# Setup placed in the step plan, expert weights of the second layer composed beside the first experts, and tables of their own for the first and last stages

**Trace summary.** How to read it: one execution, slowest core, us unless ns; L and a number is a source line. 1 busy time by engine, 2 the same in 40 slices (tenths; PEclk the granted TensorE clock), 3 DMA queues, 4 the chain that set the end, 5 groups by cost and what they waited for, 6 DMA issues and landing times.

```text
span 1574.5 us, 21312 instructions
## 1 busy us (share of the span) xinstructions
PE 1409.9 (90%) x7281; PEld 809.8 (51%) x7281; DVE 799.1 (51%) x2101; ACT 794.8 (50%) x1862; POOL 650.9 (41%) x526
## 2 busy tenths in 40 slices
PE   4896767999999999999999999999999999987885
PEld 3564334555555555554555455555555555544442
DVE  4224455455656455744575555655564554444233
ACT  1100213666566555665556465655665556556640
POOL 1001333565445534563446354544455356523320
PEclk9657877999999999999999999999999999999996
DMA  5122000000000000000000000000000000000000
GB/s 158 32 60 68 0 1 0 1 1 1 1 1 1 1 15 0 1 1 14 1 1 1 1 14 1 1 1 15 1 1 1 7 1 1 1 7 1 1 7 7
DMA packets 20388, 16.95 MB, mean 11 GB/s; under 512 B 5861, under 2 KB 16570, under 8 KB 20154
## 3 DMA queue, kind: packets, MB, share of 16 engines
q1 hardware_dynamic: 20282, 15.59, 3.5%
HBM read 13.49 MB, written 2.10 MB: 10 GB/s over the span
## 4 chain that ended last, share of the span: by engine, by line
PE 68%; DVE 15%; ACT 10%; issue 5%; DMA 1%; SPq 0%; POOL 0%; DVEq 0%; ACTq 0%; POOLq 0%
PE psum L1367 9%; PE psum L1382 7%; PE psum L1276 7%; PE psum L1396 6%; PE psum L1331 5%; ACT arena L725 5%; PE psum L1278 5%; PE psum L1277 5%; DVE negmax L1042 4%; PE psum L1423 4%; PE psum L1408 2%; PE psum L1306 2%; PE psum L1272 2%; PE psum L1307 2%; PE psum L1416 2%
## 5 line engine op out<-in xcount | busy, mean ns | idle before, releaser
L597 POOL TENSOR_TENSOR arena<-arena,rden 128x1024 f32<-128x1024 f32 (+3 forms) x256 | 321.2, 1265 | 551.1 <-DVE rden L1048 551.1
L725 ACT ACTIVATE arena<-psum,negmax 128x512 f32<-128x512 f32 (+3 forms) x512 | 264.0, 526 | 229.8 <-DVE negmax L1042 229.7
L605 POOL TENSOR_TENSOR tmp_s<-act_t,vg 128x512 f32<-128x512 f32 x128 | 163.0, 1273 | 317.1 <-DVE vg L1016 316.6
L1042 DVE TENSOR_REDUCE negmax<-psum 128x2 f32<-128x1024 f32 (+3 forms) x256 | 204.9, 821 | 89.9 <-PE psum L1371 88.3
L1367 PE MATMUL psum<-ks,qs 64*128 64x512 f32 (+3 forms) x1024 | 199.6, 479 | 23.3 <-ACT arena L725 22.8
L739 ACT ACTIVATE arena<-psum 128x1024 f32<-128x1024 f32 (+3 forms) x256 | 173.7, 708 | 72.4 <-PE psum L1382 72.2
L1382 PEld LDWEIGHTS psum<-ident,arena 128*128 128x128 f32 x1280 | 143.2, 141 | 80.6 <-issue 60.0
L1382 PE MATMUL psum<-ident,arena 128*128 128x128 f32 x1280 | 180.3, 279 | 4.2 <-DVE arena L1030 1.4
L1396 PE MATMUL psum<-arena 128*64 128x128 f32 (+3 forms) x1024 | 181.5, 455 | 2.2 <-ACT arena L739 2.2
L1016 DVE SCALAR_TENSOR_TENSOR vg<-psum,cols,tmp_u 128x512 f32<-128x512 f32 x128 | 96.1, 750 | 144.7 <-ACT act_t L687 138.4
L607 POOL TENSOR_TENSOR vg<-tmp_s,vg 128x512 f32<-128x512 f32 x128 | 164.8, 1287 | 10.0
(11 more groups left out here) (223 smaller groups left out, 2175.7 us busy)
## 6 DMA issues: line engine op xcount, KB each, us to landing
x<-in_L_attn_input_seq SPq DMA_DIRECT2D x8, 256.0 KB, 3.8
arena<-in_L_ffn_w_out SPq DMA_DIRECT2D x2, 1024.0 KB, 5.4
out_x<-x SPq DMA_DIRECT2D x8, 256.0 KB, 2.3
arena<-in_L_attn_qkv_w SPq DMA_DIRECT2D x1, 1536.0 KB, 8.3
arena<-in_L_ffn_W SPq DMA_DIRECT2D x1, 1024.0 KB, 5.9
wo<-in_L_attn_out_w SPq DMA_DIRECT2D x1, 512.0 KB, 9.6
act_t<-in_L_wmod SPq DMA_DIRECT2D x1, 384.0 KB
vg<-in_L_wmod SPq DMA_DIRECT2D x1, 384.0 KB
```

The source lines that it names most:

```text
L597: done("B", "gP", pool.tensor_tensor(p, p, rden[:, j % 2, i, :].unsqueeze(2).broadcast_to([P, 2, (TILES[i] + 1) * P]), ALU.mult))
L605: done("E", "gs", pool.tensor_tensor(tmp_s[:], act_t[:, m % 2, :], vg[:, m % 2, :], ALU.mult))
L725: done("B", "aex", act.activation(tile_prob(i)[:, a], tile_scores(i)[:, a], ACT.Exp, bias=negmax[at], accum_out=den[at]))
L1042: done("B", "vnm", dve.reduce_max(negmax[:, j % 2, i, :], tile_scores(i), AX_X, negate=True))
```

**Old kernel.**

| what | value |
|---|---|
| time, median of 3 runs (1580.69 to 2218.24) | 1585.49 us |
| time of the profiled execution | 1576.28 us |
| span of the profiled execution | 1574.5 us |
| TensorE busy (share of the span) | 1409.9 us (90%) |
| DVE busy | 799.1 us (51%) |
| ACT busy | 794.8 us (50%) |
| POOL busy | 650.9 us (41%) |
| TensorE busy from 400 to 1000 us | 572.75 of 600 us |
| TensorE busy from 1520 us to the end | 32.15 of 56 us |
| granted TensorE clock from 40 to 60, 60 to 80 and 80 to 100 us | 0.60, 0.75, 0.50 |
| granted TensorE clock from 280 to 1520 us | 1.00 |

**Computes.**

```python
# layer 0
x = x + ga * lstm(layernorm(x) * (1 + ca) + sa, w, u, bias)
h = layernorm(x) * (1 + cb) + sb
h1 = einsum('td,ehd->teh', h, W1) + low_rank(A1, B1) + b1
h3 = einsum('td,ehd->teh', h, W3) + low_rank(A3, B3) + b3
y_e = einsum('teh,edh->ted', silu(h1) * h3, W2) + low_rank(A2, B2) + b2
x = x + gb * einsum('te,ted->td', gates, y_e)
# layer 1
x = x + ga * attention(layernorm(x) * (1 + ca) + sa, qkv_w, qkv_b, out_w, out_b)
h = layernorm(x) * (1 + cb) + sb
for e in range(8):
    y = y + gates[:, e:e+1] * ((h @ w_in[e].T) @ w_out[e].T)
x = x + gb * y
```

**Change tried.** Every raw weight gets memory of its own, partly in buffers that are not yet in use; only the raw matrices of the second layer's experts still wait for others to be used up. The loads follow in a new order: the first batch and one modulation matrix first, the attention weights after W1, W3 and W2. The setup becomes a stage U with a table of places in the step of number -2, beside the first batch's stage D; its items `t` and `y`, which make `wc`, stand at places 193 to 232 and so fall into step -1, beside the first experts. A table may be replaced for one step: stages D, E and F have tables of their own for step -1, D for step -2, B for step 7, C for steps 7 and 8. In the first experts h1 and h3 have different banks, and DVE does the last product of a chunk in one instruction, where POOL takes two. The tables of all steps change by some places too.

```diff
-PE_B = dict(q=7, k=9, S=(14, 21, 29), T=(27, 36, 42), V=(50, 46, 42, 41), o=54)
-ACT_B = dict(q=8, x=(19, 25, 32), T=(28, 37, 43), k=11, attn=50)
-DVE_B = dict(m=(15, 22, 31), r=(20, 28, 36), T=(-999, -999, -999), k=-999)
-POOL_B = dict(n=(16, 24, 36))
...
+B = dict(pitch=24, o_pitch=24,
+         PE=dict(q=8, k=9, S=(14, 22, 29), T=(27, 37, 41), V=(50, 46, 42, 41), o=56),
+         ACT=dict(q=8, x=(18, 27, 32), T=(28, 38, 43), k=12, attn=51),
+         DVE=dict(m=(15, 21, 31), r=(20, 30, 34), T=(None, None, None), k=None),
+         POOL=dict(n=(15, 24, 36)),
+         bank=dict(S=(3, 3, 3), T=(5, 5, 5), q=5, k=3, ap=1))
...
+U = dict(PE=dict(mod=(12, 30), b1=(14, 16, 18, 20), w1=(22, 22, 26, 32), b3=(40, 42, 44, 47),
+                 w3=(61, 64, 68, 72), b2=(86, 86), w2=(90, 94, 98, 102),
+                 t=(193, 195, 201, 205, 209, 213, 221, 225), y=(199, 203, 207, 211, 215, 223, 227, 231)),
...
+E_FIRST = dict(pitch=5,
+               PE=dict(G=0, h3=2, h1=4, w2=16, turn=107),
+               ACT=dict(G=3, t=5, out=123),
+               DVE=dict(u=4, v=6, res=112, g=10),
+               POOL=dict(s=None),
+               bank=dict(h1=(0, 0), h3=(1, 1), G=3, y=2))
...
+SINGLE = {("E", -1): E_FIRST, ("D", -1): D_FIRST, ("F", -1): F_FIRST, ("B", 7): B_LAST, ("C", 7): C_NEXT, ("C", 8): C_LAST, ("D", -2): D_EARLY}
...
+def table(stage, it):
+
+    return SINGLE.get((stage, it), TABLES[stage])
...
+            def e_swiglu(it, m):
+
+                dve.wait_ge(EV["E"]["vv"].sem, (it + OFF["E"]) * NM + m + 1)
+                done("E", "gg", dve.scalar_tensor_tensor(out=vg[:, m % 2, :], in0=act_t[:, m % 2, :], scalar=1.0,
+                                                         in1=vg[:, m % 2, :], op0=ALU.add, op1=ALU.mult))
...
             def e_h1(it, m):
+                if it == -1 and m % 4 == 0:
+                    pe.wait_ge(set_up["w1"], m // 4 + 1)
...
+            def u_wc(it, e):
+
+
+                r, k = raw_c[e // 4], e % 4
+                if k == 0:
+                    claim(it, f"u_y{e // 4}")
+                pe.wait_ge(set_up["t"], e + 1)
+                acc = psum[:, table("U", it)["bank"]["y"][e // 4], :]
+                for f in range(FC):
+                    ins = pe.matmul(acc[:, k * P:(k + 1) * P], r[:, 2048 + (k * FC + f) * P:2048 + (k * FC + f + 1) * P],
+                                    xg[:, e % 2, f * P:(f + 1) * P], start=(f == 0), stop=(f == FC - 1))
...
+            lora_job("w1", raw1, low_a1, W1, B1, A1)
+            lora_job("w3", raw3, low_a3, W3, B3, A3)
...
+            job("qkv", (raw_qkv, qkv_w.rearrange("e h c -> e h c")))
+            job("wo", (wo[:], out_w.rearrange("(j a) d e -> (a d) j e", a=2)))
...
-            for it in range(-1, NB + 2):
+            for it in range(-2, NB + 2):
                 step(it)
```

More of the change, by code:

```diff
@@ new lines @@
+E = dict(pitch=10,
+         PE=dict(G=0, h3=2, h1=6, w2=19, turn=171),
+         ACT=dict(G=0, t=7, out=165),
+         DVE=dict(u=3, v=8, res=173, g=None),
+         POOL=dict(s=8),
+         bank=dict(h1=(0, 0), h3=(0, 0), G=0, y=2))
+F = dict(PE=dict(turn=196, V=(203, 203, 207, 207, 208, 211, 212, 217)),
+         ACT=dict(ln=195),
+         DVE=dict(ln=(179, 2), lo=199),
+         bank=dict(V=(5, 6, 5, 6, 5, 6, 5, 6), turn=7))
+C = dict(pitch=2,
+         PE=dict(res=59, turn=78, logit=80, gt=100, G=168, P=170, out=199),
+         ACT=dict(attn=51, aff=79, exp=88, gh=103, out=185),
+         DVE=dict(res=59, ln=(61, 1), top=79, gates=91, glo=102, P=167, out=200),
+         bank=dict(cG=(6, 6), cy=2, res=7, turn=7, logit=7, gt=7, out=7))
@@ new lines @@
+F_FIRST = dict(PE=dict(turn=193, V=(196, 207, 209, 211, 211, 214, 218, 230)),
+               ACT=dict(ln=197),
+               DVE=dict(ln=(165, 2), lo=190),
+               bank=dict(V=(5, 5, 5, 6, 5, 6, 5, 6), turn=7))
+B_LAST = dict(pitch=24, o_pitch=24,
+              PE=dict(q=8, k=10, S=(14, 21, 29), T=(26, 37, 41), V=(50, 46, 42, 41), o=57),
+              ACT=dict(q=8, x=(18, 26, 32), T=(27, 38, 42), k=12, attn=51),
+              DVE=dict(m=(16, 21, 31), r=(20, 30, 33), T=(None, None, None), k=None),
+              POOL=dict(n=(16, 27, 38)),
+              bank=dict(S=(3, 3, 3), T=(5, 5, 5), q=5, k=3, ap=1))
@@ new lines, in table, with runs, repeats @@
+def table(stage, it):
+    return SINGLE.get((stage, it), TABLES[stage])
+OFF = dict(U=2, D=2, E=1, F=1, B=0, C=-1)
+def runs(stage, it):
+    return it == -2 if stage == "U" else 0 <= it + OFF[stage] < NB
+def repeats(stage, key, t):
+    if stage == "B":
+        return (t["o_pitch"] if key == "o" else t["pitch"]), NP
+    if stage == "E" and key == "G":
+        return 2 * t["pitch"], NE
+    if stage == "E" and key not in ("turn", "out", "res"):
+        return t["pitch"], NM
+    if stage == "C" and key in ("G", "P"):
+        return t["pitch"], NE
+    return 1, 1
@@ new lines, in places, with here @@
+@functools.cache
+def places(engine, stage, key, index, later):
+    found = {}
+    for at in range(-2, NB + 2):
+        if runs(stage, at):
+            t = table(stage, at)
+            first = t[engine][key] if index is None else t[engine][key][index]
+            pitch, count = repeats(stage, key, t)
+            for n in range(count if first is not None else 0):
+                found.setdefault(at * PLACES + first + later + n * pitch, []).append((at, n))
+    return found
+def here(it, p, engine, stage, key, index=None, later=0):
+    return places(engine, stage, key, index, later).get(it * PLACES + p, ())
@@ L135, in step @@
         self.k += 1
[L138 to L154, removed]
 NORM_STEPS = 16
@@ L359, in plan @@
-            for s in range(3):
[L360 to L378, removed]
@@ L379, in plan @@
-            for part in "qk":
[L380 to L405, removed]
@@ L406, in plan @@
-            for k in range(2 * NT):
[L407 to L412, removed]
+            for name, n in SETUP.items():
+                for k in range(n):
+                    for at, _ in here(it, p, "PE", "U", name, k):
+                        if name != "y":
+                            banks.use(at, f"u_{name}{k}", table("U", at)["bank"][name][k], ("U", name, k))
+                        elif k % 4 == 0:
+                            banks.use(at, f"u_y{k // 4}", table("U", at)["bank"]["y"][k // 4], ("U", "y", k // 4))
@@ new lines, in plan @@
+            for s in range(3):
+                for at, j in here(it, p, "PE", "B", "S", s):
+                    for a in range(2):
+                        banks.use(at, f"S{j}_{s}_{a}", table("B", at)["bank"]["S"][s] + a,
+                                  ("B", "aex", 8 * j + 2 * BURSTS[s][-1] + a), BESIDE if a == 0 else None)
+            for at, j in here(it, p, "PE", "B", "V", NT - 1):
+                banks.use(at, f"o{j}", PO, ("B", "ao", j))
+            for s in range(3):
+                for at, j in here(it, p, "PE", "B", "T", s):
+                    for a in range(2):
+                        banks.use(at, f"turn{j}_{s}_{a}", table("B", at)["bank"]["T"][s] + a,
+                                  ("B", f"T{BURSTS[s][-1]}", j), BESIDE if a == 0 else None)
@@ new lines, in plan @@
+            for at, e in here(it, p, "PE", "E", "G"):
+                if e == 0:
+                    banks.use(at, "y", table("E", at)["bank"]["y"], ("E", "ays", 0), ("E", "pw2", NM - 1))
+                banks.use(at, f"G{e}", table("E", at)["bank"]["G"], ("E", "aG", e))
+            for at, m in here(it, p, "PE", "E", "h3"):
+                banks.use(at, f"h3_{m}", table("E", at)["bank"]["h3"][m % 2], ("E", "vu", m))
+            for at, m in here(it, p, "PE", "E", "h1"):
+                banks.use(at, f"h1_{m}", table("E", at)["bank"]["h1"][m % 2], ("E", "vv", m))
@@ new lines, in plan @@
+            for at, _ in here(it, p, "PE", "E", "turn"):
+                banks.use(at, "e_turn", table("E", at)["bank"]["h1"][0], ("E", "vx", 0))
+            for part in "qk":
+                for at, j in here(it, p, "PE", "B", part):
+                    banks.use(at, f"{part}{j}", table("B", at)["bank"][part],
+                              ("B", "aq" if part == "q" else "kk", j))
+            for name, event, k in (("res", "vx", 0), ("turn", "ah", 0), ("logit", "vlc", 0), ("gt", "vgl", 0)):
+                for at, _ in here(it, p, "PE", "C", name):
+                    banks.use(at, f"c_{name}", table("C", at)["bank"][name], ("C", event, k))
@@ new lines, in plan @@
+            for at, e in here(it, p, "PE", "C", "G"):
+                banks.use(at, f"cG{e}", table("C", at)["bank"]["cG"][e % 2], ("C", "vxg", e))
+            for at, e in here(it, p, "PE", "C", "P"):
+                if e == 0:
+                    banks.use(at, "c_y", table("C", at)["bank"]["cy"], ("C", "ays", 1), ("C", "py1", NE - 1))
+            for at, _ in here(it, p, "PE", "C", "out"):
+                banks.use(at, "c_out", table("C", at)["bank"]["out"], ("C", "vx", 1))
```

(106 more changed lines are left out.)

807 lines of the change are left out of this document (341 added, 466 removed).

**Predicted.** TensorE was taken to bound the start and the middle, at the start computing weights at a low granted clock or waiting in the first expert stage. 29 - 10 + 4 + 24 + 3 = 50 us, from 1585 to 1535, range 1510 to 1560.

**Effect.** Run time went down by 4.9%.

The changed kernel takes 1505.09 us (median of 4 runs, 1502.39 to 1507.49) beside 1584.56 us of the kernel before: a ratio of 0.9506, 95% interval 0.9473 to 0.9538. One execution of the kernel before, of 2218.24 us, was a disturbed one: it counts in the median and is left out of the ratio. The spans of the two profiled executions, 1574.5 and 1505.6 us, lie 68.9 us apart, somewhat less than the 79.5 us between the medians.

The account below looks back on a forecast made before the run.

Parts of the forecast that it names:

- two largest terms: Before and in the first experts' stage: composing moved out of setup, 29 - 10 us; two banks and one DVE instruction, 24 us.
- the middle of the kernel: Attention steps between start and end: expected to keep its time, TensorE being busy for 572.75 of 600 us.
- the chunk: First experts' stage: two banks and one DVE instruction take 1.5 us from each of 16 chunks, 24 us; tail unchanged.
- the end: Last stage: its tables may bring 3 us.
- the first weights: Setup: loading W1 ahead of the attention weights takes perhaps 4 us from the 6.4 us wait for A1.
- second layer's composing out of the setup: Before the first experts: two halves, 29 us, leave the path; 18 us return beside the experts, 10 of them counting.
- the way in which it could end slower: Eight attention steps: moved places delay scores or exponentials by 7 us each, 56 us, giving 1591 us; chance of slower 0.03.

**Why the prediction was right about the direction and too small in size.**

The forecast was 1535 us, with a range from 1510 to 1560; the kernel took 1505.09 us, below the range. The direction was right, and so were the mechanisms of the two largest terms. The step that failed outright is the one that put the middle of the kernel at nothing: it gave 9.3 us. Beside it the terms of the chunk, the end and the first weights were too small. Of the 30 us between forecast and result these terms make 19 us, after what the rest of the setup took back; the other 11 us lie in the executions that were profiled, as said at the end of this section.

The main cause of the gain is the first experts' stage, which runs without attention beside it and was made denser. With the own tables of that step taken away alone (those of the experts, of the next batch's LSTM stage and of the layer norm), the kernel took 1532.52 us and the stage 118.3 instead of 90.6 us. Of these 27.7 us, 17.5 come back when h3 gets a bank of its own and nothing else is done (100.8 us), and 9.1 us are lost when the own tables stay and only the last product of a chunk returns from DVE to POOL (99.7 us). The rest of the gain is spread over the setup, the full steps and the end. In the two profiles, 68.9 us apart, the accounts are these:

| term | forecast, us | measured, us | from |
|---|---|---|---|
| second layer's composing out of the setup, less what it costs beside the experts | 29 - 10 = 19 | 26.1 - 7.0 = 19.1 | 114.70 to 140.82 us before; stage 90.6 us with it, 83.6 without |
| earlier first weights | 4 | 7.5 | first low-rank transpose at 25.0 and 17.5 us; the wait for A1 itself 6.4 and 4.5 us |
| first experts' stage apart from the composing | 24 | 31.9 | 115.5 and 83.6 us |
| middle: steps 0 to 6 | 0 | 9.3 | -0.7 + 8.5 + 1.5 us |
| last step and end | 3 | 6.9 | 176.9 and 170.0 us |
| rest of the setup | not priced | -5.9 | 27.7 - 26.1 - 7.5 us |
| sum | 50 | 68.9 (68.8 by the rounded terms) | 1574.5 and 1505.6 us |

**The composing.** The step "composing the second layer's weights leaves the path, and 10 of its 18 us come back beside the experts" was right in kind: 7.0 us came back. That the net is 19 us in both columns is partly luck. The forecast took 29 us for two halves of 14.4, but the second half that it read, from 126.45 us on, holds five of the eight transposes, and the whole took 26.1 us; an excess of 2.9 us there met an excess of 3.0 us in what comes back. The 26.1 us also hold 2.3 us of the first batch's gating, which is done elsewhere now. With the composing put back in the setup in its new order alone, it took 17.4 us there and not 26.1, and the kernel 1510.79 us; so the move itself is worth 10.4 us, and 8.7 us come from the better order of its transposes and products and from the gating that no longer stands among them. The forecast priced all this as one move.

**The chunk.** The step "1.5 us from each of 16 chunks, and the tail as it is" had the right mechanism and the wrong sizes. With the composing put back in the setup, a chunk took 4.01 us instead of the 6.41 of the kernel before, 2.4 us less and 38.4 us in all; the tail from the last down product to the first query grew from 11.2 to 18.6 us, which gave 7.4 us back. The next batch's gating stands in that tail now, and TensorE waits there 8.1 us for DVE and ACT instead of 4.5. What the forecast missed is that TensorE's busy time falls along with its waits. With the shared tables in that step, and then with h3 in a bank of its own besides, TensorE was idle 34.9 and 24.0 us and busy 83.3 and 76.7 us for the same 291 products. Between the kernel before and the one with own tables and the composing back in the setup (195 and 202 products in the trace, about the same work), idle time fell from 35.5 to 20.0 us and busy time from 80.11 to 63.57 us. The granted clock of the stage was 0.79 and 0.88: products that take 0.39 us at 2.4 GHz took 0.63 us at 1.2 GHz, and 10 of 34 second products of an h1 or h3 ran wholly at the slower level in the former, 2 in the latter. By the records of the clock TensorE was busy for 40.0 and 12.1 us at the slower level. These products start 0.42 us apart there and 0.23 at the faster level, so an estimated 13 of the 16.5 us of busy time are the clock. The Trainium skill, page "TensorE: Matmul & The Clock Gate", section "What's actually happening", says that the default state is throttled and that activity releases the throttle; this stage agrees, with the numbers just given. The setup doesn't (below).

**The middle.** The step that failed outright is "the middle, with TensorE busy for 572.75 of 600 us, I expect to keep its time". A busy share of 95% was read as a floor, but five full steps held 38.3 us of idle TensorE. Places moved, most by one to three and a few by up to twelve, took 11.9 us of it away, against 3.5 us more of busy time: the scores' wait for ACT fell from 8.0 to 3.4 us and the second layer's gate spreads' from 7.9 to 3.4 us. With only the shared tables put back to their old places, the kernel took 1510.7 us, the five steps 835.1 us again instead of 827.0, and the two waits 8.1 and 7.9 us again. The forecast did consider that the moved places matter, but only as the way in which it could end slower.

**The end.** "The tables of the last stage may bring 3 us" was too small, and the cause that it names is one of two that each suffice. With the own tables of the last steps taken away, the kernel took 1504.85 us and its last part 170.5 us, against 170.0 with them and 176.9 before: the moved shared places make the 6.9 us without them. With the shared places put back and the own tables kept, the last part took 168.9 us, so the own tables do it without the moved places too. On top of the other, neither brings anything that these runs show.

**The setup.** "Loading W1 ahead takes perhaps 4 us" was to come from the 6.4 us that TensorE waited for A1. The first low-rank transposes start 7.5 us earlier, but that wait shrank only to 4.5 us, by 1.9. TensorE's first work starts 3.0 us earlier (at 9.4 instead of 12.4 us), and the products of the second modulation matrix, which stood ahead of that wait before, come later now. They are part of the 5.9 us by which the rest of the setup was longer in this profile. Work that stood elsewhere before comes to 5.6 us: the second modulation (2.73 us) and the first batch's logits and gate turn (1.88 and 1.02 us), which stood among the composing. But this execution also ran fewer products of the setup at the faster clock than the kernel before (below), so the split stays open. Five other profiles with the same setup end it at 109.1 to 111.9 us instead of 114.6, so single executions differ by up to 5.5 us there. The medians lie 79.5 us apart and the profiles 68.9: the profiled execution of the changed kernel, 1507.49 us, lay 2.4 us above its median, and that of the kernel before, 1576.28 us, 8.3 us below the median of its timed runs. In which stage those runs lost their time stays open, as only one execution of that kernel was profiled.

**What to carry to other kernels.**

In a pipeline that is driven by one table for all steps, the first and the last step are other programs: fewer stages run, nothing fills the gaps, and a bank or an engine that is cheap to share in the full step sets the pace. Here a schedule of its own paid for the first step (27.7 us) and not for the last (0.5 us at most, once the shared places had moved). Look there for two results in one bank whose reader is another engine, and price the wait together with the clock that TensorE loses over it. Look also at the tail: while the chunks became shorter here, the time from the last of them to the next stage grew by 7.4 us. And a share of 95% busy is no floor: multiply the idle rest by the length of the stretch before calling a reordering neutral.

**What the runs showed of the hardware.**

Busy time did not bring a high granted clock everywhere. While it composes the first layer's weights (products of 128 columns, half of them with 16 rows), TensorE is busy with hardly a gap and yet is at the slower level for long stretches, while the first experts' stage gets the faster one, also where TensorE is less busy. The first rows are from the windows of the changed kernel (length, busy time of TensorE, its weight loads, DVE, ACT, POOL; granted clock; DMA):

```profile
80.00:100.00 20.00, 19.12 (x60) 13.37 (x60) 5.48 (x25) 4.19 (x6) 0.00 (x0) 0.50 0.36 106
...
140.00:160.00 20.00, 19.85 (x81) 12.63 (x80) 12.87 (x20) 6.37 (x10) 0.00 (x0) 1.00 0.00 1
160.00:180.00 20.00, 16.49 (x54) 8.65 (x52) 15.07 (x41) 6.72 (x11) 0.00 (x0) 1.00 0.00 1
```

The kernel before shows the same kind of work without any gap, and with no DMA beside it, at the slower level:

```profile
100.00:114.00 14.00, 14.00 (x43) 9.75 (x41) 1.38 (x2) 0.78 (x1) 0.00 (x0) 0.50 0.00 0
```

Why this work stays there is not shown. At the slower level two of these products take 0.79 us from the start of the first to the end of the second, at the faster one 0.48. In the changed kernel's profile 4 of 96 such pairs in the setup took 0.6 us or less, in the kernel before 16, and in the run that put the shared tables back to their old places, whose setup is that of the changed kernel, 18; there the setup ended at 109.7 instead of 114.6 us. Fourteen pairs of 0.31 us make 4.3 of those 4.9 us.

A window's granted clock can also mislead at the start of a profile. The changed kernel's profile holds no record of the clock before 53.3 us, and a window counts time without a record as full speed. So its window from 30 to 40 us gives 1.00, while the pairs in it take as long as at 0.50. In the run just named, whose records start at 22.2 us, the same stretch gives 0.50, with pairs of the same length. The first two rows are from the windows of the changed kernel and of that run, the others from the changed kernel's TensorE timeline:

```profile
30.00:40.00 10.00, 10.00 (x33) 7.42 (x32) 1.14 (x2) 1.97 (x3) 0.00 (x0) 1.00 0.80 238
```

```profile
30.00:40.00 10.00, 10.00 (x36) 7.91 (x35) 1.98 (x8) 1.97 (x3) 0.00 (x0) 0.50 0.81 251
```

```profile
35.20 0.79 PE L1383 MATMUL psum<-ks,tmp_s 16*128 16x128 f32 x2
35.92 0.80 PE L1382 MATMUL psum<-ident,arena 128*128 128x128 f32 x2
```

Where the two differ, the durations of like instructions are the safer reading. The clocks of the stages above, from 109 us on, are covered by records.
